# A pairwise-interaction tower: other pass sizes, another choice of pairs for the second half of the batch

### What does this kernel compute?

```python
def _L0_rec_ref(x, W):                      # x (1024, 40, 64), W (780, 64, 64), float32
    i_idx, j_idx = np.triu_indices(40, k=1) # the 780 pairs of fields
    vi, vj = x[:, i_idx, :], x[:, j_idx, :]
    viW = jnp.einsum('bpd,pde->bpe', vi, W)
    return jnp.einsum('bpe,bpe->bp', viW, vj)

e = jnp.stack([tbl_f[ids[:, f]] for f in range(40)], axis=1)   # tables of 1000 to 125000 rows of 64
z = _L0_rec_ref(e, L0_rec_W)                                  # (1024, 780)
h = jnp.concatenate([z, dense_ctx], axis=1)                   # dense_ctx (1024, 16)
h = jnp.maximum(h @ W_top1 + b_top1, 0.0)                     # (796, 512)
h = jnp.maximum(h @ W_top2 + b_top2, 0.0)                     # (512, 256)
y = h @ W_top3                                                # (256, 1)
```

### Which lines change?

- The passes have one, three and four tiles instead of two, two and four. A fields unit holds as many pairs as fit 512 columns: four of 128 columns, one of 384, one of 512.
- The choice which pairs are rows units becomes a choice per half of the batch: (4, 14) for the first, as before, and (4, 9) for the second. A number in it is the stage from which one more block of eight fields is done as rows. For the second half this gives 27 blocks of rows with 184 summed blocks of columns, where 22 with 224 were; both halves use seven row tiles of W_top1, which is laid out once per half and loaded again for the second.
- The ids come in two DMAs, those of the first pass first.
- In the first pass the weights of stage k wait until the gathers of stage k - 3 have landed.
- Constants: product slots 15 to 14, field tiles 6 to 7, ScalarE's sums in steps of two pairs rather than four, quotas, backlogs and the rehearsal's thresholds. GpSimd always halves twice.

```diff
@@ -12,44 +12,54 @@
 P = 128
 BANK = 512
 HALVES = 2
-PASSES = ((0, 2), (2, 4), (4, 8))
+PASSES = ((0, 1), (1, 4), (4, 8))
 PAIRED = 1
 TURN_BANKS = 2
 TURN_SLOTS = 3
 SUM_BANKS = 1
-PRODUCT_SLOTS = 15
-SCALAR_PAIRS = 4
+PRODUCT_SLOTS = 14
+SCALAR_PAIRS = 2
 W_COLUMNS = 5120
 W_LOADS = 8
 STAGED_TILES = 24
 X_STACKS = 16
-FIELD_TILES = 6
+FIELD_TILES = 7
 GROUP = 32
-FIRST_BLOCK = 4
-LATER_BLOCK = 14
+BLOCKS_FROM = ((4, 14), (4, 9))
 FEW = 2
-RUN = 10
-
-UNITS_AHEAD = 3
+RUN = 9
+
+UNITS_AHEAD = 2
 X_AHEAD = 5
+LOADS_AHEAD = 3
 LAG = 10
 MLP_PACE = 0.6
-GATHER_SLACK = 4000
-PACE = 1.4
-
-QUOTA = ({"scalar": 0.84, "gpsimd": 0.06, "vector": 0.10},
-         {"scalar": 0.72, "gpsimd": 0.28, "vector": 0.00},
-         {"scalar": 0.72, "gpsimd": 0.28, "vector": 0.00})
-BACKLOG = {"scalar": 22937, "gpsimd": 36858, "vector": 15098}
-HALVE_TWICE = 0.7
+GATHER_SLACK = 9000
+PACE = 1.2
+
+QUOTA = ({"scalar": 0.92, "gpsimd": 0.00, "vector": 0.08},
+         {"scalar": 0.80, "gpsimd": 0.20, "vector": 0.00},
+         {"scalar": 0.58, "gpsimd": 0.42, "vector": 0.00})
+BACKLOG = {"scalar": 22937, "gpsimd": 14152, "vector": 24734}
+HALVE_TWICE = 1.0
+
+
+def width_of(k, D):
+
+
+    return 2 * k * D + (2 * D if k % 2 else 0)
+
+
+def offset(k, D):
+    return sum(width_of(j, D) for j in range(k))
 
 
 class Layout:
 
 
 
-    def __init__(self, F, D):
-        self.F, self.D = F, D
+    def __init__(self, F, D, blocks_from):
+        self.F, self.D, self.blocks_from = F, D, blocks_from
         self.width = BANK // D
         self.combos = [(k, b) for k in range(F // 2) for b in range(self.row_blocks(k))]
         self.rows = len(self.combos) * 2 * self.width
@@ -69,17 +79,11 @@
         assert self.dense + 16 <= P and self.tiles == 7
 
     def row_blocks(self, k):
-        return 0 if k < FIRST_BLOCK else 1 if k < LATER_BLOCK else 2
+        return sum(k >= first for first in self.blocks_from)
 
     def first(self, k):
 
         return self.row_blocks(k) * self.width // 2
-
-    def width_of(self, k):
-        return 2 * k * self.D + (2 * self.D if k % 2 else 0)
-
-    def offset(self, k):
-        return sum(self.width_of(j) for j in range(k))
 
     def place(self, q):
 
...
@@ -154,8 +158,8 @@
             self.units += self.stage_units(p, k)
             self.of_stage.append(range(first, len(self.units)))
         self.stage_of = [s for s, span in enumerate(self.of_stage) for _ in span]
-        self.loaded = [s for s, (_, k) in enumerate(self.stages) if layout.width_of(k)]
-        self.load_at, self.load_after = self.rings([layout.width_of(self.stages[s][1]) for s in self.loaded],
+        self.loaded = [s for s, (_, k) in enumerate(self.stages) if width_of(k, D)]
+        self.load_at, self.load_after = self.rings([width_of(self.stages[s][1], D) for s in self.loaded],
                                                         W_COLUMNS, 2)
         self.staged = [s for s, (_, k) in enumerate(self.stages) if 2 * k >= 16]
         self.staged_at, self.staged_after = self.rings([self.tiles_of(self.stages[s][0]) for s in self.staged],
@@ -167,11 +171,11 @@
         self.group_of = [g for g, (_, k0, k1) in enumerate(self.groups) for _ in range(k0, k1)]
         self.half_stages = sum(t1 <= self.NB for _, t1 in PASSES) * (F // 2)
         width = B // HALVES
-        all_tiles = [*range(layout.tiles)]
-        late = [layout.row_tiles - 1, layout.tiles - 1]
-        early = [t for t in all_tiles if t not in late]
-        for p in range(HALVES):
+        for p, layout in enumerate(layouts):
             w = width // 2
+            all_tiles = [*range(layout.tiles)]
+            late = [layout.row_tiles - 1, layout.tiles - 1]
+            early = [t for t in all_tiles if t not in late]
             if p < HALVES - 1:
                 self.tasks += [Task("zt", p, n, 0, width) for n in range(layout.row_tiles)]
                 for c in range(0, width, w):
@@ -190,9 +194,13 @@
                     self.tasks += [Task("y", p, 0, c, c + w)]
         self.last_zt = max(t for t, task in enumerate(self.tasks) if task.kind == "zt" and task.p == 0)
         self.last_h1 = max(t for t, task in enumerate(self.tasks) if task.kind == "h1" and task.p == 0)
-        self.in_bank = [[u for u, unit in enumerate(self.units) if unit.p == p
-                         and any(layout.place(q)[0] == b for q in unit.blocks)]
-                        for p in range(len(PASSES)) for b in range(layout.sum_tiles)]
+        self.banks, self.in_bank = [], []
+        for p in range(len(PASSES)):
+            layout = self.layout(p)
+            for b in range(layout.sum_tiles):
+                self.banks.append((p, b))
+                self.in_bank.append([u for u, unit in enumerate(self.units) if unit.p == p
+                                     and any(layout.place(q)[0] == b for q in unit.blocks)])
         self.out_by = {}
         self.turns, self.side = [], []
         self.slot_of, self.slot_before = {}, {}
@@ -217,20 +225,32 @@
         before = 0 if p == len(PASSES) - 1 else PASSES[p][0] * P * X_STACKS
         return before + k % X_STACKS * wide, wide
 
+    def load_paced(self, n):
+
+
+        p, k = self.stages[self.loaded[n]]
+        return k - LOADS_AHEAD if p == 0 and k > LOADS_AHEAD else None
+
     def half_of(self, p):
         return PASSES[p][0] // self.NB
 
+    def layout(self, p):
+        return self.layouts[self.half_of(p)]
+
     def stage_units(self, p, k):
 
 
-        layout = self.layout
+        layout = self.layout(p)
         wide = self.tiles_of(p) * P
         step = max(1, BANK // wide)
         rows = [Unit(p, k, "rows", tile=t, b=b) for b in range(layout.row_blocks(k)) for t in range(*PASSES[p])]
         others = []
-        for m in range(layout.first(k), k, step):
-            ms = range(m, min(k, m + step))
-            others.append(Unit(p, k, "fields", m0=m, m1=ms[-1] + 1, wide=wide,
+        m = layout.first(k)
+        while m < k:
+            ms = [j for j in range(m, min(k, m + step)) if j // X_STACKS == m // X_STACKS and
+                  layout.place(layout.block_of[k, j, 0])[0] == layout.place(layout.block_of[k, m, 0])[0]]
+            m = ms[-1] + 1
+            others.append(Unit(p, k, "fields", m0=ms[0], m1=m, wide=wide,
                                blocks=[layout.block_of[k, j, g] for g in range(2) for j in ms]))
         if k % 2:
             others.append(Unit(p, k, "own", m0=k - 1, m1=k, wide=wide,
@@ -240,19 +260,20 @@
         return [unit for *_, unit in sorted(at, key=lambda e: e[:2])]
 
     def bank(self, unit, q):
-        return unit.p * self.layout.sum_tiles + self.layout.place(q)[0]
+        return self.banks.index((unit.p, self.layout(unit.p).place(q)[0]))
 
     def banks_of(self, half, tile):
 
 
-        b = tile - self.layout.row_tiles
-        return [p * self.layout.sum_tiles + b for p in range(len(PASSES)) if self.half_of(p) == half] if b >= 0 else []
+        b = tile - self.layouts[half].row_tiles
+        return [n for n, (p, c) in enumerate(self.banks) if self.half_of(p) == half and c == b]
 
     def zt_needs(self, task):
 
         first = task.p * self.NB
-        per = P // (2 * self.layout.width)
-        mine = self.layout.combos[task.n * per:(task.n + 1) * per]
+        layout = self.layouts[task.p]
+        per = P // (2 * layout.width)
+        mine = layout.combos[task.n * per:(task.n + 1) * per]
         return [u for u, unit in enumerate(self.units)
                 if unit.kind == "rows" and (unit.k, unit.b) in mine
                 and first + task.c0 // P <= unit.tile < first + -(-task.c1 // P)]
...
@@ -346,12 +367,13 @@
         def sync():
             n = todo["load"]
             if n < len(self.loaded) and (self.load_after[n] is None or units_done(self.loaded[self.load_after[n]])) and (
-                    n < W_LOADS or units_done(self.loaded[n - W_LOADS])):
-                return ("load", n), *dma(475, max(400, 2.2 * layout.width_of(stages[self.loaded[n]][1])))
+                    n < W_LOADS or units_done(self.loaded[n - W_LOADS])) and (
+                    self.load_paced(n) is None or have(("gather", 0, 2 * self.load_paced(n) + 1))):
+                return ("load", n), *dma(475, max(400, 2.2 * width_of(stages[self.loaded[n]][1], self.D)))
             if late_loads and late_loads[0] == "w1" and n > len(self.loaded) // 3:
                 return ("w1", 0), 4000, 8000
-            if late_loads and late_loads[0] == "dense" and have(("mlp", self.last_h1)):
-                return ("dense", 0), 500, 3000
+            if late_loads and late_loads[0] == "next" and have(("mlp", self.last_h1)):
+                return ("next", 0), 1000, 9000
             return None
 
         def halving(u):
...
@@ -622,7 +642,7 @@
         w_sb = sb("w_sb", [P, W_COLUMNS])
         xt = sb("xt", [P, X_STACKS * WIDTH])
         prod = sb("prod", [P, PRODUCT_SLOTS, TURN_BANKS * BANK])
-        z = sb("z", [P, NB, layout.rows])
```

(104 more changed lines are left out.)

### What did one profiled run look like?

One profiled execution on the slowest core, in us unless ns is written; L12 is line 12 of the kernel. 1 busy time (PEld: TensorE's weight loads), 2 busy tenths in 40 slices (PEclk: granted clock), 3 DMA queues, 4 the chain that ended last, 5 costly groups with the idle time before them and its releaser, 6 DMA issues.

```text
span 632.8 us, 13853 instructions
## 1 busy us (share of the span) xinstructions
PE 601.4 (95%) x3856; PEld 295.1 (47%) x3856; DVE 482.5 (76%) x465; ACT 550.1 (87%) x4325; POOL 383.1 (61%) x404
## 2 busy tenths in 40 slices
PE   0779899999999999999999999999999999999997
PEld 0335555555555655565355434454333333333355
DVE  0368798999799999998865787875799999976600
ACT  1089899999999999999999999975589999999842
POOL 5777777777787878887787787777622212121100
PEclk9999899999999999999999999999999999999999
DMA  6141444438542444432422112223112220200000
GB/s 200 26 111 26 128 143 128 131 101 272 167 119 75 128 151 129 133 111 64 144 62 66 23 29 75 67 84 87 20 67 68 75 77 2 84 1 1 1 1 1
DMA packets 21791, 53.40 MB, mean 84 GB/s; under 512 B 7730, under 2 KB 9138, under 8 KB 19795
## 3 DMA queue, kind: packets, MB, share of 16 engines
q1 hardware_dynamic: 11474, 42.02, 19.9%
q0 software_dynamic: 10240, 10.51, 8.0%
HBM read 52.50 MB, written 0.00 MB: 83 GB/s over the span
## 4 chain that ended last, share of the span: by engine, by line
PE 87%; POOL 8%; issue 3%; DMA 1%; ACT 0%; DVE 0%; POOLq 0%; DVEq 0%; ACTq 0%
PE uacc L969 28%; PE uacc L959 23%; PE zacc L982 17%; PE side L1010 7%; POOL emb L781 5%; PE side L941 3%; POOL staged L781 3%; PE uacc L963 3%; PE side L1015 1%; PE uacc L1010 1%; PE uacc L1015 1%; DMA staged<-in_tbl,idx 1%; PE uacc L1002 0%; PE side L997 0%; DMA idx<-in_ids 0%
## 5 line engine op out<-in xcount | busy, mean ns | idle before, releaser
L812 ACT ACTIVATE prod<-prod 128x64 f32<-128x64 f32 x2112 | 504.9, 247 | 22.1 <-DVE prod L874 22.1
L812 ACT ACTIVATION_READ_ACCUMULATOR prod<-prod 128x1 f32 x2112 | 408.0, 193 | 0.0
L874 DVE TENSOR_TENSOR prod<-uacc,xt 128x1024 f32<-128x1024 f32 (+1 forms) x244 | 270.9, 1130 | 78.2 <-PE uacc L969 72.6
L874 DVE TENSOR_TENSOR prod<-uacc,emb 128x1024 f32<-128x1024 f32 x176 | 213.4, 1218 | 35.0 <-PE uacc L959 33.9
L969 PE MATMUL uacc<-xt,w_sb 64*128 64x256 f32 (+1 forms) x1224 | 214.3, 464 | 1.4 <-ACT xt L803 1.4
L781 POOL DMA_INDIRECT staged<-in_tbl,idx x192 | 181.5, 945 | 55.8 <-issue 54.1
L959 PE MATMUL uacc<-w_sb,xt 64*128 64x512 f32 x704 | 184.6, 606 | 1.3 <-ACT xt L803 0.9
L969 PEld LDWEIGHTS uacc<-xt,w_sb 64*128 64x128 f32 x1224 | 113.2, 188 | 92.0 <-issue 62.0
L792 POOL TENSOR_TENSOR prod<-prod 128x512 f32<-128x512 f32 x80 | 80.4, 1006 | 118.9 <-DVE prod L874 115.2
L781 POOL DMA_INDIRECT emb<-in_tbl,idx x128 | 121.0, 946 | 40.7 <-issue 36.4
L982 PE MATMUL zacc<-prod,pick 128*32 128x256 f32 (+1 forms) x1344 | 126.7, 457 | 1.8 <-DVE prod L874 1.8
(11 more groups left out here) (33 smaller groups left out, 97.2 us busy)
## 6 DMA issues: line engine op xcount, KB each, us to landing
w_sb<-in_weights SPq DMA_DIRECT2D x6, 1152.0 KB
w_sb<-in_weights SPq DMA_DIRECT2D x6, 1024.0 KB, 5.0
w_sb<-in_weights SPq DMA_DIRECT2D x6, 896.0 KB, 4.6
w_sb<-in_weights SPq DMA_DIRECT2D x6, 768.0 KB, 4.2
w_sb<-in_weights SPq DMA_DIRECT2D x6, 640.0 KB
w_sb<-in_weights SPq DMA_DIRECT2D x3, 1280.0 KB, 5.9
w_sb<-in_weights SPq DMA_DIRECT2D x6, 512.0 KB, 7.9
staged<-in_tbl,idx POOLq DMA_INDIRECT x192, 2.4
```

What stands on the lines that cost most here:

```text
L812: last = act.activation(pv[:, j * D:(j + 1) * D], pv[:, j * D:(j + 1) * D], ACT.Copy, accum_out=zv[:, j:j + 1])
L874: dve.tensor_tensor(v, u_in, e, ALU.mult).then_inc(prod_ready, 1)
```

### How fast was the old version?

| | |
|---|---|
| median of 3 runs | 633.51 us (633.51 to 633.6) |
| profiled execution, its own time | 634.76 us |
| its span | 632.8 us |
| TensorE busy | 601.4 us, 95% |
| ScalarE busy | 550.1 us, 87% |
| VectorE busy | 482.5 us, 76% |
| GpSimd busy | 383.1 us, 61% |
| granted TensorE clock, mean | 0.997 |
| chain that ended last | PE 87%, POOL 8%, issue 3%, DMA 1% |

### What was expected?

The prediction took TensorE as the bound. From 633.5 us it took 10 for the start and 10 for the second half's choice of pairs, and added 6 of losses: 619.5 us, range 611 to 629.

### What happened to the run time?

The kernel needs nearly the same time, 0.24% more.

The changed kernel takes 635.06 us (median of 20 runs, 634.51 to 637.45), the kernel before 633.64 us (median of 20 runs beside it). The ratio is 1.0024, 95% interval 1.0017 to 1.0031: 0.24% slower, where 619.5 us, 2.2% faster, was forecast. The two profiled executions do not show this difference (634.79 against 634.76 us, spans of 632.7 and 632.8 us), since that of before lies at the upper end of its runs: in it TensorE ran for some 4 us at the lower clock behind a pause at 73 us, which costs it nearly 2 us (the two timelines stand with the fifth experiment).

The account below looks back on a forecast made before the run.

Parts of the forecast that it names:

- The start: Before 80 us: with a first pass of one tile, TensorE's idle time falls from 25.8 to about 16 us; gain 10 us.
- The losses in the first two passes: First two passes: slower narrow matmuls and gather stalls, less what wider units give back; together about 6 us lost.
- weight loads that set the pace at 128 columns: First pass, 448 fields matmuls: a 92 ns weight load outlasts the 72 ns matmul; some 10 us lost, 2 if not.
- widths of 384 give back: Fields units 384 columns wide win back 3 us of the loss at 128 columns.
- 2 us of stalls: Second pass: each stage needs six gathers, taking 7.5 us; priced at 2 us of stalls.
- The choice of pairs: Second half: summing matmuls fall by 11.2 us, one more transposed row tile costs 1.3 us; gain 10 us.
- The strongest way to slower: First two passes: weight loads cost 10 us, gather waits and ScalarE holding product slots 14; about 637 us; slower: chance 0.09.

Follow-up runs that it names:

- the fifth experiment: The kernel before with the choice of pairs alone, and its late row tile multiplied over all 128 rows: 629.94 us, ratio to before 0.9944.

### Why was the prediction wrong?

The prediction said 619.5 us by 10 us from a shorter start, 10 us from the choice of pairs in the second half, and 6 us of losses. Measured were 635.06 us against 633.64 us, a ratio of 1.0024.

**The main cause.** TensorE was named as the bound, and that was right: from 80 to 600 us it is idle for 4.0 us in the changed kernel, and with 254 us of ScalarE's 567 us of work left out the kernel still took 635.0 us. But the change hardly altered TensorE's time. Counted from the start of one matmul to the start of the next, the first half of the batch went from 298.4 to 299.6 us in the two traces and the second from 334.4 to 333.1 us. What was gained, 5.2 us of waiting at the start and 8.6 us of summing matmuls, was paid back in costs that the prediction put at nothing and that show as busy time: changes of TensorE's kind of work (between products over 64 rows, sums over 32 columns and matmuls over the whole array, 0.1 us each before the change and often 0.1 us behind it), half-filled summing steps (four summing matmuls run side by side, and a last step with two of them takes as long), and a row tile of 64 rows among tiles of 128. The row tile was shown by taking it away (3.1 us); the other two are read from the traces and were not tried by themselves.

**The start.** The step "25.8 us of idle time before 80 us becomes about 16" held: it became 16.3. The step from that to "10 us gained" failed. A smaller pass starts earlier, but the next one needs six gathers for each stage from a GpSimd that issues one every 1.25 us, so waits came back behind 80 us (3.0 us of idle time from 80 to 300 us, 0.3 before, most of it for gathers), and more of the waits are short. Over the whole first half, waits fell from 29.9 to 24.7 us: 5.2 us, half of what was forecast, and some 1 us of that is the low clock in the trace of before.

**The losses in the first two passes.** They were put at 6 us: weight loads that set the pace at 128 columns, less 3 us that widths of 384 give back, and 2 us of stalls. The sum was too small by a little, and the reasons were wrong. The weight loads did not set the pace at 128 columns (75 ns a matmul, where the line through 256 and 512 columns gives 72 and the weight load 92). Instead TensorE changed its kind of work 194 times rather than 163 before the first half was done, which with the other small excesses cost 4.3 us, and the 3 us to be given back did not come: the summing took 2.9 us more, as units of 384 columns hold two blocks where those of 256 columns held four, so a run of an odd number of them fills half of its last step. With the choice of pairs undone, so that passes and their constants stood alone, the kernel took 636.6 us, 3.0 us more than before. It goes with the passes rather than the constants: the first half ended at 295.8 us with the old passes and the new constants, at 296.4 and 296.7 us with both old, and at 299.2 to 299.6 us with both new. In whole kernel time this is not shown: with the old passes and the new constants the kernel took 635.5 us, as a new wait of 3.4 us and 5 us at the lower clock came behind the first half.

**The choice of pairs.** Forecast 10 us; alone it gained 0.7 us (632.9 us, ratio 0.9991, 0.9982 to 1.0001). The products on TensorE kept their time, as said (170.6 us in both), and the summing fell by 8.6 us where 11.2 were forecast: 18% fewer blocks (184 for 224) took 15% less time (48.6 for 57.2 us), as some steps are half full. Then the term that was left out: the new choice leaves 64 rows in the last row tile of the second half's top layer. TensorE takes it in turn with matmuls over 128 rows, and each change costs it about 0.1 us; a period of 1.3 us became 1.7 us, eight times, in the tail. Multiplying over 128 rows instead, with zero weights, took 3.1 us off the changed kernel (631.98 us) and 2.9 us off the kernel with the choice alone (629.94 us, ratio 0.9944, 0.9927 to 0.996). So the choice is worth 3.7 us without that tile. Of the other 5.5 us of the 8.6, 1.3 us went to the further transposed tile and the top layers, 1.8 us to waits and 1.1 us to small excesses in the second half, and 1.3 us was left as gain; these are read from the traces of before and after and were not tried by themselves.

**The strongest way to slower** was put at weight loads, gathers and product slots, for about 637 us. The measured 635.06 us lies near it by luck: gathers had a part in it, but the weight loads had none, and with nearly half of ScalarE's work left out the median did not move.

**What the two traces hide.** The medians are 1.4 us apart and the two profiled executions are of the same length, since that of before ran at the lower clock behind a pause at 73 us. Two kernels in which TensorE does the same work in the same order up to 365 us ended the first half at 296.4 and 296.7 us, not 298.4. Against these the first half became 2.5 to 3.2 us longer and the second 1.3 us shorter, 1.2 to 1.9 us in all, where the medians differ by 1.4. What stays open is what the changes of kind and the half-filled steps cost when one of them alone is taken away, and whether GpSimd's larger share of the sums (419 us busy, 383 before) delays gathers.

### What carries over to other kernels?

Where TensorE is busy all the time, price a change by the steps from the start of one matmul to the next, not by busy or idle time: changes between tiled and full matmuls, and tiles left empty, are hidden in busy time. Before a layout is changed, look at what is left for the last tile: 64 rows among tiles of 128 cost here 3.1 us more than 128 rows with zeros. And a start shortened by a smaller first pass counts only as far as the supply, here one gather per 1.25 us, keeps up with the pass behind it.

### What did the hardware show beyond what I had expected?

- A change of TensorE's kind of work has a fixed price that does not depend on the width: the last step ahead of it is 97 ns longer at 256, 384 and 512 columns alike (306 for 209 ns, 412 for 315, 519 for 422), and 96 ns at 128 (201 for 105), and the first pair of a unit behind it 104 ns longer.
- A matmul over 64 rows counts as such a change when its neighbours go over 128 rows, even where nothing else runs beside it: its steps took 305 to 320 ns instead of 215 at 256 columns. Over 112 rows they took 215 to 220 ns.
- The low clock level after a pause, and not after each: 1.9 us without work in the kernel before (ahead of 74.97 us) was followed by a granted clock of 0.66 from 75 to 80 us, and 3.4 us in the kernel with the old passes and the new constants by 0.50 from 308 to 313 us. But 1.6 us at the same place in the kernel with the choice of pairs alone and its late tile over 128 rows was followed by 1.00, and so was a wait of 2.05 us ahead of 35.20 us in before.
